# Sums of a recurrent scan from two rounded matmuls, and bias products four heads at a time

## The chip, the cores and the metric

The kernel runs on one core of a Trainium2 chip. The metric is the device time of one launch in microseconds (us); a median over several runs is given. Six engines matter: TensorE (PE; its weight loads are listed as PEld), VectorE (DVE), ScalarE (ACT), GpSimd (POOL) and SyncE (SP), which issues the DMAs. Each works through its own list of instructions in order, and they meet only at semaphores.

## The reference

The model is a sequence of four blocks on x (4 batches, 256 tokens, 256 channels) with a context of 512 tokens: a Perceiver-like attention with an MLP (L0), two RWKV blocks (L1, L2), and a block of two cross attentions and an MLP (L3). The change touches the RWKV blocks and a preparation for the cross attentions that is computed during them. The recurrence of an RWKV block has 32 heads of 8 channels:

```python
def step(s, rkvw):
    r_t, k_t, v_t, w_t = rkvw
    a = k_t[..., :, None] * v_t[..., None, :]
    out = jnp.einsum('bhi,bhij->bhj', r_t, u * a + s)
    s = a + w_t[..., :, None] * s
    return (s, out)
```

In the cross attentions (16 heads of 128 channels, model width 256) the keys and values get one more row, `bias_k` and `bias_v`. Instead of a 513th key the kernel computes, ahead of time, for each head the product of the query weights with `bias_k` (a 256-vector per head), and the product of the output weights with `bias_v - bv` (also 256 per head, plus one row for the sum of the `bv`).

## The kernel before, in words

Channels lie on partitions. The recurrence is one VectorE scan over tokens for each pair (value channel j of 8, half of the channels), so a block needs 16 steps for two batches. The four batches are cut into two halves h = 0, 1 of two batches (512 columns each), and the two blocks are r = 0, 1. So there are four stretches of 16 steps: (0,0), (0,1), (1,0), (1,1).

A step `it` passes four engines. TensorE spreads channel j of the values over its head's partitions (`rwkv_spread`, L828; two matmuls of rounded fp32, the high and the low part of the values, L838). VectorE multiplies that by the keys (L1217) and scans (L1225) into one of two state tiles `SE`. GpSimd multiplies the state by the receptance into one of two tiles `RS` (L1863). TensorE sums the product over the head's channels with a matrix that also takes the mean off, accumulating eight steps in one PSUM bank (`rwkv_reduce`, L841; a plain fp32 matmul, L850, which the trace lists as two records). Two waits close the ring: the product of step `it` waits for the sum of step `it - 2` (the `RS` tile), and the scan of step `it` waits for the product of step `it - 2` (the `SE` tile).

What else a stretch does is written out by hand in `places()` (L101). Each stretch has 33 places, two for a step, and at the end of a place every engine runs its share of zero or more named parts: those ahead of the next half's scan (`before_steps`) or those behind the last half's (`after_steps`). All engines go through the same list, so the list is the order of each queue. At an even place TensorE does the spread of the next step and the sum of the step two back; VectorE does the product with the keys at the even place and the scan at the odd one; GpSimd its product at the odd one. ScalarE has nothing to do in a step; it only runs parts. Behind a scan follow `g0` (ScalarE copies and squares the centred sums out of two PSUM banks, four instructions, two of which wait for the first eight steps only), `g1` (group means and standard deviations), `g2`, `wo`, `x1`, the second norm `n2a` to `n2c`, `shift0`, and the feed-forward `fk`, `fr`, `fv`, `x2`.

For h = 0 the preparation of the cross attentions stands among these parts: `pk0` to `pk3` (`prep_keys`, L731, in PSUM bank 1) and `pv0` to `pv3` (`prep_values`, L744, in bank 3), four heads in each part. The weights of all 16 heads lie in the tile `PREP` (2 MB), which SyncE fills with the query weights, refills with the output weights once `pk3` is done, and so on for the second layer. A key product has weights of 128 columns and a moving operand of one column (L740); 32 of them per layer, 64 records. A value product has 17 weight columns and 256 moving ones (L752); 16 per layer, 32 records, all into the same 17 partitions. The part `wo` uses bank 1 next and waits for the copy of the key products; `fr` does so with bank 3 and the values.

In the first attention (`by_values`, L690, matmul at L701) the kernel already has matmuls of 32 weight columns that write to four groups of 32 partitions in turn.

## Time and profile before

| | |
|---|---|
| time, median of 3 runs | 2064.91 us (2062.64 to 2065.93) |
| time of the profiled execution | 2065.35 us |
| span of the profile | 2063.4 us |
| mean granted TensorE clock | 0.955 of full speed |
| busy: PE, PEld, DVE, ACT, POOL | 1867.3, 1407.4, 1403.7, 943.5, 525.7 us |
| the four scans | 464 to 803 us |
| the serial rest of the second RWKV block | 803 to 845 us |

The span is the time between the first and the last instruction of the profiled execution, and the time around it (2 us) is the launch's. A matmul's record includes its fill and drain, so records of back-to-back matmuls overlap; the distance of their starts is what one costs. "Busy" counts overlapped time once. PEclk is the granted clock as a share of 2.4 GHz; 0.50 is 1.2 GHz.

### The profile page before, as it was taken

The page shows a single profiled execution, that of the slowest core. Times are in us where ns is not written, and L with a number is a line of the kernel's source. Part 1 is how long each engine was busy: PE and PEld are TensorE (multiplying, and loading weights), DVE is VectorE, ACT ScalarE, POOL GpSimd, SP SyncE. Part 2 cuts the span into 40 slices and gives each one's busy share as a digit, 9 for nine tenths or more (in the row PEclk, how much of TensorE's full clock was granted, in tenths as well). Part 3 has the DMA queues.
Part 4 walks back from the last instruction along what each step waited for, and adds up shares of the span by engine and source line. Part 5 has one row for each costly group of instructions (what it writes and reads, how often), then busy time and mean ns, then how long its engine had stood idle before and what let it go on. Part 6 is the DMA issues. An engine that isn't in the chain of part 4 may idle for free.

```text
span 2063.4 us, 30981 instructions
## 1 busy us (share of the span) xinstructions
PE 1867.3 (90%) x10184; PEld 1407.4 (68%) x10184; DVE 1403.7 (68%) x3122; ACT 943.5 (46%) x2035; POOL 525.7 (25%) x948
## 2 busy tenths in 40 slices
PE   7888898988987897599999999996999999999969
PEld 4545455633543454488888988885888889888846
DVE  6566574048867676458887887875587878788740
ACT  2444454231223233345555555553455556555531
POOL 3000001002212121124343343422243433334210
PEclk9999999998999999699999999998899999999989
DMA  3000002020110011100000000000000000000010
GB/s 135 16 1 16 1 2 102 1 101 0 41 41 1 0 41 41 31 9 21 14 20 8 20 18 15 10 14 18 8 19 17 20 8 20 17 16 10 1 41 21
DMA packets 18506, 48.41 MB, mean 23 GB/s; under 512 B 2292, under 2 KB 8823, under 8 KB 16631
## 3 DMA queue, kind: packets, MB, share of 16 engines
q1 hardware_dynamic: 18424, 47.33, 6.9%
q8 instruction: 49, 0.80, 0.2%
q14 instruction: 33, 0.27, 0.0%
HBM read 46.21 MB, written 1.05 MB: 23 GB/s over the span
## 4 chain that ended last, share of the span: by engine, by line
PE 50%; DVE 6%; issue 3%; ACT 3%; DVEq 0%; ACTq 0%
PE psum L944 39%; PE psum L981 5%; PE psum L601 1%; PE psum L593 1%; ACT arena L1678 1%; DVE a_probs_low L1434 1%; DVE small L1383 1%; PE psum L1068 1%; PE psum L1045 1%; PE psum L901 0%; DVE x_by_token L1408 0%; DVE arena L1116 0%; PE psum L580 0%; PE psum L1046 0%; DVE small L1395 0%
## 5 line engine op out<-in xcount | busy, mean ns | idle before, releaser
L1772 POOL TENSOR_TENSOR arena<-arena,small 128x32 f32<-128x32 f32 x256 | 61.4, 240 | 708.8 <-DVE small L1395 708.8
L1678 ACT ACTIVATE arena<-psum,small 128x512 f32<-128x512 f32 x256 | 175.6, 686 | 135.9 <-DVE small L1389 132.4
L944 PE MATMUL psum<-a_probs_high,a_values_high 128*128 128x256 f32 x512 | 147.6, 288 | 36.0 <-issue 21.5
L1383 DVE TENSOR_REDUCE small<-psum 128x1 f32<-128x512 f32 x256 | 174.4, 681 | 3.7 <-PE psum L944 3.7
L1434 DVE TENSOR_TENSOR a_probs_low<-psum,a_probs_high 128x512 fp32r<-128x512 f32 x256 | 176.2, 689 | 1.0 <-ACT a_probs_high L1702 1.0
L1773 POOL TENSOR_SCALAR arena<-arena,small 128x480 f32<-128x480 f32 x256 | 170.9, 668 | 0.0
L1669 ACT ACTIVATE a_keys_high<-psum,arena 128x512 fp32r<-128x512 f32 x128 | 88.1, 688 | 163.8 <-PE psum L944 163.8
L1863 POOL TENSOR_TENSOR arena<-arena 128x512 f32<-128x512 f32 x64 | 80.2, 1253 | 300.8 <-DVE arena L1225 208.0
L981 PE MATMUL psum<-selections,arena 128*128 128x128 f32 x1024 | 154.4, 274 | 0.0
L1702 ACT ACTIVATE a_probs_high<-psum 128x512 fp32r<-128x512 f32 x256 | 151.5, 592 | 2.5 <-PE psum L981 0.7
L944 PE MATMUL psum<-a_value_weights_high,ctx_high 128*128 128x256 f32 x512 | 144.6, 282 | 0.4 <-DVE a_queries_low L1364 0.4
L944 PE MATMUL psum<-a_probs_low,a_values_high 128*128 128x256 f32 x512 | 144.1, 281 | 0.0
L944 PE MATMUL psum<-a_probs_high,a_values_low 128*128 128x256 f32 x512 | 143.9, 281 | 0.0
L944 PE MATMUL psum<-a_value_weights_high,ctx_low 128*128 128x256 f32 x512 | 143.3, 280 | 0.0
L944 PE MATMUL psum<-a_value_weights_low,ctx_high 128*128 128x256 f32 x512 | 142.9, 279 | 0.0
L1544 ACT ACTIVATE arena<-psum 128x512 f32<-128x512 f32 x192 | 112.8, 597 | 65.1 <-PE psum L687 62.7
L1667 ACT ACTIVATE a_values_high<-psum 128x512 fp32r<-128x512 f32 x128 | 76.6, 598 | 135.7 <-PE psum L944 135.7
L981 PEld LDWEIGHTS psum<-selections,arena 128*128 128x128 f32 x1024 | 122.7, 141 | 13.2 <-issue 0.2
L944 PEld LDWEIGHTS psum<-a_probs_high,a_values_high 128*128 128x128 f32 x512 | 96.3, 188 | 47.9 <-issue 45.5
L1364 DVE SCALAR_TENSOR_TENSOR a_keys_low<-psum,arena,a_keys_high 128x512 fp32r<-128x512 f32 x128 | 95.9, 749 | 48.3 <-ACT a_keys_high L1669 47.9
L944 PE MATMUL psum<-ctx_high,a_weights_high 128*128 128x512 f32 x256 | 103.2, 403 | 11.5 <-DVE a_rows_low L1353 11.1
L1401 DVE TENSOR_TENSOR a_heads_low<-psum,a_heads_high 128x256 fp32r<-128x256 f32 x128 | 54.3, 425 | 86.0 <-ACT a_heads_high L1683 86.0
(251 smaller groups left out, 5046.1 us busy)
## 6 DMA issues: line engine op xcount, KB each, us to landing
arena<-in_wp SPq DMA_DIRECT2D x32, 257.0 KB, 2.6
arena<-in_w SPq DMA_DIRECT2D x4, 1024.0 KB, 5.9
ctx_by_channel<-in_wqt SPq DMA_DIRECT2D x2, 2048.0 KB, 11.2
ctx_by_channel<-in_wof SPq DMA_DIRECT2D x2, 2048.0 KB, 8.1
arena<-in_wo SPq DMA_DIRECT2D x32, 128.0 KB, 2.0
arena<-in_wv SPq DMA_DIRECT2D x16, 256.0 KB, 2.7
rwkv_weights<-in_rw SPq DMA_DIRECT2D x1, 3040.0 KB, 9.8
arena<-in_rw SPq DMA_DIRECT2D x1, 3040.0 KB, 9.9
```

The costliest lines, as they stand in the source:

```text
L944: ins = mm(out, x[u], y[v], start=k == 0 and j == 0, stop=k == len(lhsTs) - 1 and j == len(PARTS) - 1)
L981: ins = pe.transpose(PS[:, T_BANKS[n % 2], k * P:(k + 1) * P], P3[:, n % 4, k * P:(k + 1) * P], IDENT)
L1364: ins = dve.scalar_tensor_tensor(dst, bank, WB[p][:, WHICH[what]:WHICH[what] + 1], high.bitcast(F32), ALU.add, ALU.subtract)
L1383: dve.tensor_reduce(small(0, n, p), PS[:, n % 2, :], AX.X, ALU.max).then_inc(a_mx, 1)
L1434: dve.tensor_tensor(PT3[n // 2 % 2][1][:, :, cols], PS[:, T_BANKS[n % 2], :].rearrange("p (k n) -> p k n", k=KT3), PT3[n // 2 % 2][0][:, : ...
L1544: A(PT0[c % 4][:, r, :], PS[:, 4 + t % 2, :], ACT.Exp, scale=1.0 / D0).then_inc(p_exp, 1)
L1667: ins = A(dst, bank.rearrange("p (k n) -> p k n", k=2), ACT.Copy)
L1669: ins = A(dst, bank, ACT.Identity, bias=WB[p][:, WHICH[what]:WHICH[what] + 1])
L1678: A(P3[:, n % 4, :], PS[:, n % 2, :], ACT.Exp, bias=small(1, n, p), scale=SCALE3, accum_out=small(2, n, p)).then_inc(a_exp, 1)
L1702: A(PT3[n // 2 % 2][0][:, :, (n % 2) * P:(n % 2 + 1) * P], PS[:, T_BANKS[n % 2], :].rearrange("p (k n) -> p k n", k=KT3), ACT.Copy).then_i ...
L1773: pool.tensor_scalar(row[:, LEAD:], row[:, LEAD:], rec, 1.0, ALU.mult, ALU.mult).then_inc(a_p, 1)
L1863: pool.tensor_tensor(by_batch(H.RS[it % 2]), H.SE[it % 2][:, :, 0:T], by_batch(H.RC[:, ct, :]), ALU.mult).then_inc(r_rs[h], 1)
```

## The change

There are two edits.

*The sums of a step.* The product in `RS` is split in two: ScalarE copies it to a rounded-fp32 tile `RSH`, GpSimd subtracts that from `RS` into the rounded tile `RSL`, and TensorE sums both with a rounded copy of the selection matrix. So ScalarE gets an instruction at each even place, GpSimd one more, and TensorE's sum of step `it - 2` moves from place 2 it to place 2 it + 1; the last two sums are made at place 32. The product of step `it` now waits for the subtraction of step `it - 2` in place of the sum. `RSH` lies where `Z` was, `RSL` where the first mixed tile was, which is also where `g0` writes the centred sums: all four instructions of `g0` now wait for the last sum. One more semaphore is made free by counting the bonus products on another.

*The products with the biases.* `pk0` makes all 16 key products of a layer, as 16 matmuls with 32 weight columns (the bias of the head in one of them, zeros in the others, prepared by GpSimd in a "strip") and 256 moving columns, in four groups of 32 partitions. ScalarE copies the sum (`pk1`), TensorE transposes it in two halves (`pk2`), ScalarE copies the result (`pk3`). `pv0` does the same with the values; ScalarE copies the sum (`pv1`), and one fp32 matmul adds the four groups (`pv2`), copied by `pv3`. GpSimd fills the strips at `g0` of h = 0, ahead of its first product of the stretch. SyncE may refill `PREP` behind `pk0`.

```diff
@@ Half
+            self.RSH, self.RSL = (nc.alloc_sbuf_tensor_at(f"r_rs_{name}{h}", [P, 2 * HN], F32R, offset=arena_at + 4 * at)[:, :]
+                                  .rearrange("p (k n) -> p k n", k=2) for name, at in (("high", at_z), ("low", at_x5)))
...
@@ sync
-                    sp.wait_ge(a_gp, a + 1)
+                    sp.wait_ge(a_gp, 2 * a + 1)
                     sp.dma_start(PREP, d[f"l3_{a + 1}"]["wof"]).then_inc(ld_prep, 16)
...
@@ tensor
+            def by_group(bank, strip, a):
+                for m in range(H3 // 4):
+                    for j in range(4):
+                        ins = mm(PS[32 * j:32 * j + 32, bank, 0:E], strip[:, 4 * m + j, :], PREP[:, 4 * m + j, :],
+                                 start=m == 0, stop=m == H3 // 4 - 1)
+                return ins
...
             def prep_keys(a, part):
                 if part == 0:
                     pe.wait_ge(ld_prep, 32 * a + 16)
                     pe.wait_ge(r_sq[0], CT * a + CT)
+                    pe.wait_ge(a_dv, 2 * a + 3)
+                    by_group(1, KEY_STRIP, a).then_inc(a_gp, 1)
+                elif part == 2:
+                    pe.wait_ge(a_g, 2 * a + 1)
+                    for ct in range(CT):
+                        pe.transpose(PS[:, 1, ct * P:(ct + 1) * P], KEY_SUM[:, ct * P:(ct + 1) * P], IDENT)
+                    mm(PS[0:32, 1, E:E + H3], ONES32[:, :], QK[a], start=True, stop=True).then_inc(a_gp, 1)
...
@@ rwkv_reduce
-                pe.wait_ge(r_rs[h], STEPS * r + it + 1)
-                mm(bank, RED[:, j, :], H.RS[it % 2], start=False, stop=j == S8 - 1).then_inc(r_red[h], 1)
+                pe.wait_ge(r_rsl[h], STEPS * r + it + 1)
+                mm(bank, RED_R[:, j, :], H.RSH[:, it % 2, :], start=False, stop=False)
+                mm(bank, RED_R[:, j, :], H.RSL[:, it % 2, :], start=False, stop=j == S8 - 1).then_inc(r_red[h], 1)
@@ rwkv_step of tensor
-                if not odd and it > 1:
+                if odd and it > 1:
                     rwkv_reduce(r, h, it - 2)
                 if it == STEPS:
+                    rwkv_reduce(r, h, it - 2)
                     rwkv_reduce(r, h, it - 1)
@@ scalar
                 elif name == "g0":
                     for ct in range(CT):
-                        act.wait_ge(r_red[h], STEPS * r + 8 * ct + 8)
+                        act.wait_ge(r_red[h], STEPS * (r + 1))
...
+            def rwkv_step(r, h, place):
+                it, odd = divmod(place, 2)
+                if odd or it == 0:
+                    return
+                H, it = HALVES[h], it - 1
+                act.wait_ge(r_rs[h], STEPS * r + it + 1)
+                if it >= 2:
+                    act.wait_ge(r_red[h], STEPS * r + it - 1)
+                elif it == 0:
+                    act.wait_ge(r_unit[h], 11 * (r + 1))
+                A(H.RSH[:, it % 2, :], H.RS[it % 2], ACT.Copy).then_inc(r_rsh[h], 1)
@@ gpsimd, rwkv_step
                     if not odd:
+                        if it > 0:
+                            last = it - 1
+                            pool.wait_ge(r_rsh[h], STEPS * r + last + 1)
+                            pool.tensor_tensor(H.RSL[:, last % 2, :], H.RS[last % 2], H.RSH[:, last % 2, :].bitcast(F32), ALU.subtract)\
+                                .then_inc(r_rsl[h], 1)
                         return
...
                     if it >= 2:
-                        pool.wait_ge(r_red[h], STEPS * r + it - 1)
+                        pool.wait_ge(r_rsl[h], STEPS * r + it - 1)
...
@@ gpsimd, parts
+                        elif name == "g0" and h == 0:
+                            ins = pool.memset(strips[:, 0:2 * 512], 0.0).then_inc(a_one, 1)
+                            pool.wait_ge(a_one, 6 + r + 1)
...
```

## Rows read from the trace of the kernel before

**Rows 1.** Busy time of each engine in five stretches; first row: columns

```profile
core 0: us, PE busy (x) PEld busy (x) DVE busy (x) ACT busy (x) POOL busy (x), PEclk, DMA share, GB/s
464.00:532.00 68.00, 61.63 (x147) 27.43 (x148) 61.20 (x89) 15.40 (x24) 21.18 (x18) 0.90 0.00 0
532.00:640.00 108.00, 98.43 (x319) 52.28 (x320) 75.31 (x134) 31.86 (x51) 20.19 (x18) 0.94 0.11 39
640.00:738.00 98.00, 81.55 (x216) 40.36 (x215) 71.91 (x131) 30.41 (x46) 19.31 (x18) 0.93 0.00 1
738.00:803.00 65.00, 61.65 (x237) 38.01 (x237) 52.48 (x90) 15.86 (x26) 19.73 (x16) 0.92 0.19 65
803.00:845.00 42.00, 23.53 (x69) 14.43 (x67) 17.09 (x44) 14.47 (x22) 0.00 (x0) 0.80 0.00 0
```

**Rows 2.** Waits of GpSimd from 464 to 803 us

```profile
POOL arena L1863 <- DVE arena L1225: 208.0, 41, 48.7
POOL arena L1863 <- PE psum L850: 92.8, 22, 8.5
```

**Rows 3.** Timeline of TensorE: start us, us, instruction, count

```profile
529.33 1.88 PE L850 MATMUL psum<-arena,selections 128*128 128x512 f32 x4
...
533.08 0.39 PE L838 MATMUL psum<-r_v_low,spread 128*128 128x512 f32 x1
...
533.31 0.40 PE L838 MATMUL psum<-r_v_high,spread 128*128 128x512 f32 x1
...
535.96 3.63 PE L740 MATMUL psum<-channel_vectors,ctx_by_channel 128*128 128x1 f32 x32
...
543.39 3.92 PE L740 MATMUL psum<-channel_vectors,ctx_by_channel 128*128 128x1 f32 x32
...
565.67 5.35 PE L752 MATMUL psum<-ctx_by_channel,bias_value_less 128*17 128x256 f32 x24
```

**Rows 4.** Lines 1606 and 1863: duration in ns, least, median, most

```profile
L1606 ACT ACTIVATE r_v_high<-arena x8: 621/622/623, 457.2 to 731.5; 128x512 fp32r<-128x512 f32 x8
...
L1863 POOL TENSOR_TENSOR arena<-arena x64: 1087/1260/2096, 466.8 to 798.2; 128x512 f32<-128x512 f32 x64
```

**Rows 5.** Timeline at the end of the first scan, GpSimd and TensorE

```profile
530.50 1.33 POOL L1863 TENSOR_TENSOR arena<-arena 128x512 f32<-128x512 f32 x1 [2.48 <-PE psum L850]
...
531.89 1.12 PE L850 MATMUL psum<-arena,selections 128*128 128x512 f32 x2 [0.68 <-POOL arena L1863]
```

**Rows 6.** Two scans, a product of GpSimd; all scans of 464 to 532

```profile
492.19 1.23 DVE L1225 TENSOR_TENSOR_SCAN arena<-arena 128x514 f32<-128x514 f32 x1
...
494.16 1.69 DVE L1225 TENSOR_TENSOR_SCAN arena<-arena 128x514 f32<-128x514 f32 x1
...
493.50 1.26 POOL L1863 TENSOR_TENSOR arena<-arena 128x512 f32<-128x512 f32 x1 [2.02 <-DVE arena L1225]
...
L1225 DVE TENSOR_TENSOR_SCAN arena<-arena 128x514 f32<-128x514 f32 x16 | 23.4, 1461 | 1.8 <-issue 0.4
```

**Rows 7.** Timeline of TensorE in the first attention, line 701

```profile
245.76 1.07 PE L701 MATMUL psum<-arena 128*32 128x256 f32 x16
```

**Rows 8.** Two stretches (columns of group 1), and TensorE's timeline in the first

```profile
547.00:553.00 6.00, 6.00 (x15) 4.19 (x16) 0.42 (x1) 1.53 (x3) 1.09 (x1) 0.50 0.75 262
...
752.00:761.00 9.00, 9.00 (x27) 6.46 (x27) 7.43 (x9) 1.53 (x3) 2.19 (x2) 0.50 0.34 93
...
550.18 5.21 PE L894 MATMUL psum<-rwkv_weights,arena 128*128 128x256 f32 x16
```

**Rows 9.** Timeline of TensorE: group means (L881), last feed-forward product (L922)

```profile
533.77 1.88 PE L881 MATMUL psum<-arena,selections 128*128 128x512 f32 x4
...
581.91 3.62 PE L922 MATMUL psum<-rwkv_weights,arena 128*128 128x256 f32 x16
...
641.83 1.88 PE L881 MATMUL psum<-arena,selections 128*128 128x512 f32 x4
...
679.31 3.62 PE L922 MATMUL psum<-rwkv_weights,arena 128*128 128x256 f32 x16
```

More of the change, by code:

```diff
@@ L140 @@
 CVEC += [(f"l3_{n}", 2) for n in ("ln1_w", "ln1_b", "ln2_w", "ln2_b", "lnm_w", "lnm_b")]
-CVEC += [("l3_b1", 8)] + [(f"{_n}{_k}", 16) for _k in (1, 2) for _n in ("bias_v", "bv", "bias_k", "bq")] + [("eps6", 1), ("eps5", 1)]
+CVEC += [("l3_b1", 8)] + [(f"{_n}{_k}", 16) for _k in (1, 2) for _n in ("bias_v", "bv", "bias_k", "bq")] + [("group", 17), ("eps6", 1), ("eps5", 1)]
 CAT, _at = {}, 0
@@ L180, in build @@
     REP, RED, ONES8, MEAN8, CENTER, IDENT = SEL[:, 0:8], SEL[:, 8:16], SEL[:, 16], SEL[:, 17], SEL[:, 18], SEL[:, 19]
-    REP_R = nc.alloc_sbuf_tensor_at("spread", [P, S8 * P], F32R, offset=sel_at)[:, :].rearrange("p (k m) -> p k m", k=S8)
+    REP_R, RED_R = (nc.alloc_sbuf_tensor_at(name, [P, S8 * P], F32R, offset=sel_at + 4 * k * S8 * P)[:, :].rearrange("p (k m) -> p k m", k=S8)
+                    for k, name in enumerate(("spread", "reduce")))
     crow_at = -(-nc.sbuf_base // 32) * 32
@@ L287, in __init__ @@
             self.XX = c1(CT * HN, "p (c n) -> p c n", c=CT)
+            at_z = c1.at
             self.Z = c1(2 * HN, "p (k n) -> p k n", k=2)
@@ L308, in build @@
     RW = [RWA[:, :], RWB]
+    strips = ARENA[:, HALVES[0].at_states:HALVES[0].at_states + 3 * 512]
+    KEY_STRIP, VALUE_STRIP = (strips[:, 512 * k:512 * k + 512].rearrange("p (h m) -> p h m", m=32) for k in range(2))
+    KEY_SUM, VALUE_SUM = (strips[:, 1024 + 256 * k:1280 + 256 * k] for k in range(2))
     def half_bank(h, k):
@@ L733, in prep_keys @@
                     pe.wait_ge(ld_prep, 32 * a + 16)
-                    pe.wait_ge(a_dv, a + 1)
                     pe.wait_ge(r_sq[0], CT * a + CT)
-                for h in range(H3 // PK_PARTS * part, H3 // PK_PARTS * (part + 1)):
-                    bias_k = CV[:, CAT[f"bias_k{a + 1}"] + h:CAT[f"bias_k{a + 1}"] + h + 1]
+                    pe.wait_ge(a_dv, 2 * a + 3)
+                    by_group(1, KEY_STRIP, a).then_inc(a_gp, 1)
+                elif part == 2:
+                    pe.wait_ge(a_g, 2 * a + 1)
                     for ct in range(CT):
-                        mm(PS[:, 1, ct * H3 + h:ct * H3 + h + 1], PREP[:, h, ct * P:(ct + 1) * P], bias_k, start=True, stop=True)
-                if part == PK_PARTS - 1:
-                    mm(PS[0:32, 1, CT * H3:(CT + 1) * H3], ONES32[:, :], QK[a], start=True, stop=True).then_inc(a_gp, 1)
+                        pe.transpose(PS[:, 1, ct * P:(ct + 1) * P], KEY_SUM[:, ct * P:(ct + 1) * P], IDENT)
+                    mm(PS[0:32, 1, E:E + H3], ONES32[:, :], QK[a], start=True, stop=True).then_inc(a_gp, 1)
             def prep_values(a, part):
@@ L746, in prep_values @@
                     pe.wait_ge(ld_prep, 32 * a + 32)
+                    pe.wait_ge(r_x[0], NT * a + HT)
+                    pe.wait_ge(a_dv, 2 * a + 4)
+                    by_group(3, VALUE_STRIP, a).then_inc(a_bvp, 1)
+                elif part == 2:
                     pe.wait_ge(ld_bo, 16 * (a + 1))
-                    pe.wait_ge(r_x[0], NT * a + HT)
-                DVH = DV[a].rearrange("p (h k) -> p h k", k=17)
-                for h in range(H3 // PK_PARTS * part, H3 // PK_PARTS * (part + 1)):
-                    mm(PS[0:17, 3, 0:E], DVH[:, h, :], PREP[:, h, :], start=h == 0, stop=False)
-                if part == PK_PARTS - 1:
+                    pe.wait_ge(a_bv, 2 * a + 1)
+                    mm(PS[0:17, 3, 0:E], CV[:, CAT["group"]:CAT["group"] + 17], VALUE_SUM, start=True, stop=False)
                     mm(PS[0:17, 3, 0:E], LAST17, BO[a], start=False, stop=True).then_inc(a_bvp, 1)
@@ L1639, in rwkv_part @@
                         A(H.RR[:, i, :], half_bank(h, 2 + i % 2)[:, 0:E], ACT.Sigmoid).then_inc(r_act[h], 1)
+            def rwkv_step(r, h, place):
[9 more added lines that the diff above has]
+                A(H.RSH[:, it % 2, :], H.RS[it % 2], ACT.Copy).then_inc(r_rsh[h], 1)
             def rwkv():
-                for _, parts in PLACES:
+                for step, parts in PLACES:
+                    if step:
+                        rwkv_step(*step)
                     for part in parts:
@@ L1877, in _ @@
                             ins.then_inc(r_we0[h], 1)
+                        elif name == "g0" and h == 0:
+                            ins = pool.memset(strips[:, 0:2 * 512], 0.0).then_inc(a_one, 1)
+                            pool.wait_ge(a_one, 6 + r + 1)
+                            at = CAT[f"bias_k{r + 1}"]
+                            for m in range(H3 // 4):
+                                ins = pool.tensor_tensor(KEY_STRIP[:, 4 * m:4 * m + 4, m], CV[:, at + 4 * m:at + 4 * m + 4],
+                                                         ONE[:, 0:1].broadcast_to([P, 4]), ALU.mult)
+                            ins.then_inc(a_dv, 1)
+                            pool.tensor_scalar(VALUE_STRIP[:, :, 0:17], DV[r].rearrange("p (h k) -> p h k", k=17), 1.0, 1.0,
+                                               ALU.mult, ALU.mult).then_inc(a_dv, 1)
             if stop >= 3:
@@ L1967, in layout @@
     put("q_b", cols(f["L0_xattn_q_b"][None]))
+    put("group", (np.arange(P)[:, None] % 32 == np.arange(17)[None]) * 1.0)
     put("k_b", cols(kv_b[:, :, 0]))
```

44 lines of the change are left out of this document (26 added, 18 removed).

## The prediction

> **What bounds the kernel now.** The change touches only the stage between the first and the last attention, 464 to 845 us of the span. I read the busy time by stretch first [rows 1]: the four scans take 68, 108, 98 and 65 us, and I call them A, B, C and D; behind D stand 42 us of serial work. TensorE is busy for 61.6, 98.4, 81.6 and 61.7 us of them, so it looks like the bound, but VectorE, which runs the scan itself, is busy for 61.2, 75.3, 71.9 and 52.5. In A VectorE has only 6.8 us to give, in D 12.5; only in B and C (33 and 26 us) is there room. So however much TensorE work goes, A and D can't shrink by more than their VectorE idle time. Second, the waits of GpSimd [rows 2]: its product waits 208 us for the scan (that is order) and 92.8 us for a sum of TensorE; TensorE stands behind GpSimd, not the other way. This is what lets a longer way from product to sum be hidden.
>
> By a rule of the Trainium skill (Perfetto Trace Analysis, Identifying the Most-Contended Engine) the busy time of matmuls is no good measure of how near TensorE is to its limit, and the busy share of weight loads is a better one. By that measure TensorE in A stands at 27.4 of 68 us [rows 1], and time freed on it there would be worth nothing; that is the second rival below.
>
> **The sums of a step.** Before, a step's sum is one fp32 matmul of 512 columns, two records. Four such records in a row took 1.88 us with the tail of the last [rows 3]; 24 records of 256 columns took 5.35, .22 each, so a 512-column record is .43 and a sum .86. The rounded matmuls of the spread start .23 apart (533.08, 533.31) [rows 3], so two cost .46. TensorE gets back .40 a step, 64 x .40 = 25.6 us, 6.4 in each stretch.
> What is added: a ScalarE copy 128x512 to the rounded type, .62 (the same form stands in [rows 4]), and a GpSimd subtraction of two 128x512 tiles. The trace has none of that size; the nearest row is the product itself, 1.09 at the least, 1.26 in the middle, 2.10 at the most [rows 4]; I take 1.25, the ends stay for the range. A sum that came .06 after its product (531.83 to 531.89 [rows 5]) now comes .62 + 1.25 and three handovers of about .07 later, 2.1 us. Within a stretch the sum is also issued one place later, and TensorE was the late one [rows 2], so I cost this at nothing there; if that cover went, it would be 2.1 us a step.
> It counts in two places. First, GpSimd's loop: product, copy on ScalarE, subtraction, next product, all in order, 1.25 + .62 + 1.25 + 3 x .07 = 3.3 us a step, 53 us for 16. A and D give it 68 and 65. It fits with 15 and 12 us to spare, and ScalarE's other work (15.4 and 15.9 us there [rows 1]) stands in the same queue ahead of the copies: what waits behind a copy that waits for its product are the evictions of matmul results and the table loads of that place, and TensorE waits for those. Second, at the end of a stretch: TensorE does the last two sums before the next spread. There the 2.1 us less two shorter sums (.8) stay: 1.3 at the end of A, where the sum was on time [rows 5]. At the ends of B, C and D TensorE itself was late, and I take nothing.
> GpSimd's other price is VectorE's time. A scan alone took 1.23; one that ran while .6 us of a GpSimd product was left took 1.69 [rows 6]. Over A the 16 scans average 1.461 [rows 6], 16 x .23 = 3.7 us lost to 21.2 us of GpSimd. Subtractions double GpSimd's time, so I take 3.7 us more in A and D, where VectorE is nearly full, and 2 to 2.5 in B and C, where steps are further apart. Bounds: nothing, if they fall beside the spread product, which reads PSUM, and 15 us a stretch, if three quarters (.46 of .6) of 20 us were lost.
> One more: the tile of the low parts is where the centred sums are written later, so ScalarE starts those four evictions after the last sum, not two of them eight steps before: two more of about .6, 1.2 us. It is bare only behind D; elsewhere the spreads of the next scan come first.
>
> **The products with the biases.** Per layer 64 one-column records took 3.63 + 3.92 = 7.55 us, the 32 of values 7.1 at the rate of 24 in 5.35 [rows 3], together 14.7. The first attention has the new form already, 32 weight columns into four partition groups: 16 records of 256 columns took 1.07 us [rows 7], where one after another they would be 3.5; with the last one's tail 32 take 1.9. Keys also get two transposes and values one fp32 matmul, each under .5; 2.3 + 2.4 = 4.7 us a layer. TensorE gets back 10 us in B and 10 in D.
> The Trainium skill (TensorE: Matmul & The Clock Gate, Part 3: Packing small matmuls) gives 2.38 times for three column tiles at once. An estimate from that figure, at the same efficiency for four (3.2 times), makes 32 records 2.2 us; by the row they are 1.9. The four products would differ by 1.2 us in all; the row has the form itself, so it decides.
> The one-column products also leave a slow clock behind: from 547 to 553 and 752 to 761 the granted clock is .50, 1.2 GHz [rows 8], though TensorE is busy; in the first of these 16 records took 5.21 us [rows 8], where .22 each makes 3.5. I take this as part of the price of the keys.
> On the path: B and C do the same work but for these products and the place at which they start. From the group means to the last product of the feed-forward B takes 581.91 - 533.77 = 48.1 us, C 679.31 - 641.83 = 37.5 [rows 9]. The 10.6 between are what 14.7 us of products, slow clock included, cost. At 4.7 in place of 14.7 it is 3.4. TensorE now waits for the copied sum before it transposes, and ScalarE has a copy of a step in front of that: I take .75 twice. Gain 10.6 - 3.4 - 1.5 = 5.7. The strips are filled by GpSimd, a fill and five small operations, I take 2.5 us from the size of its other rows; they lie between two stretches, ahead of the first product, and hold back nothing else; if they were late, TensorE would wait as long ahead of the keys.
>
> **The sum.** A: of 6.4 us given back VectorE can use half its idle 6.8, 3.4; less 3.7: .3 slower. End of A: 1.3 slower. B: 5.7, and of the sums, half on the chain as TensorE is not always the last, 3.2; less 2.5: 6.4 faster. C: 3.2 less 2: 1.2 faster. D: TensorE drops to 61.7 - 6.4 - 10 = 45, VectorE rises to 56.2, GpSimd's loop needs 3 us until its first product, 53, and about 5 for ScalarE's own blocks (table loads ahead of a copy): 61 of 65, 4 faster; behind it 1.2 slower. All: -.3 - 1.3 + 6.4 + 1.2 + 4 - 1.2 = 8.8 us faster. The profiled execution took 2065.35, of it 2063.4 span; its median is 2064.91, .4 less. 2064.9 - 8.8 = **2056 us**. This kernel's runs lie within 2062.64 to 2065.93, so .2%, about 4 us, is the least that can be told from no change.
>
> **The rivals.** (1) GpSimd's loop becomes the bound in A and D. For it: every queue here is in order, and the copies share ScalarE with parts that wait for TensorE. Against it: 15 and 12 us to spare. It decides from 68 / 16 = 4.25 us a step in A, 4.06 in D. At 4.7 a step, that is if a copy stands 1.4 us behind other work on average, 16 steps need 75: A +7, D with 3 us ahead +13, B and C gain nothing from the sums and pay their 4.5 of contention, B keeps its 5.7: 7 + 13 + 1.3 + 1.2 + 4.5 - 5.7 = 21 slower, 2086; at 4.3 a step A +1 and D +7 give 2074. The nearer end is the likelier, and I take 2075 for this case. (2) The freed TensorE time is worth little: VectorE and the chain of dependent parts set all four stretches, as the 12.5 us of D and the 6.8 of A suggest, and contention eats it. Then the sums just pay for the contention, and B's 5.7 and the end costs stay: 5.7 - 1.3 - 1.2 = 3.2, 2062. (3) TensorE's time comes back nearly whole, because the slow clock goes too and contention falls beside PSUM reads: A 4, B 10 + 6.4, C 5, D 10 less ends 2.5: 33 faster, 2032. For it: TensorE busy 98 of 108 in B; against it VectorE's idle time in A and D. (4) The change doesn't do what it says: the four tiles run one after another in this place, 32 x .22 = 7.0 us for each where it was 7.55 and 7.1, so without B's 5.7 the sum is 3.1 faster, 2062.
>
> **Chances.** My forecast .50 (2046 to 2060), rival 3 .12, rival 2 and rival 4 together .20 (.17 and .03), rival 1 .18. So faster .62, same .20, slower .18. The likeliest's own range is 2046 to 2060; to leave out no more than 2 in 10 it must reach half into rivals 1 and 3: 2038 to 2073.
>
> **What would show it.** Right: two records of about .23 spacing per sum; bias products in under 2.5 us a layer and a clock of 2.4 GHz behind them; B shorter by 5 us or more; A within 3 us of 68; GpSimd busy twice as long, and its waits for TensorE gone but waits for ScalarE's copy in their place. Wrong: TensorE waiting in the sum for GpSimd's subtraction inside a stretch, scans above 1.7 us on average, copies on ScalarE that start over 1.4 us after their products, or time moved after 845 us, where nothing is changed.

## The result, and the profile after

The changed kernel takes 2107.46 us (median of 4 runs, 2106.88 to 2107.58), the kernel before beside it 2063.77. The ratio is 1.0207, with an interval of 1.0192 to 1.0223: **2.1% slower**, where I had forecast 8.8 us faster and a range that ended at 2073.

The busy time by stretch of the changed kernel, the cuts lying near the same events as in [rows 1] (the columns are those of its first row):

```profile
464.00:546.00 82.00, 63.66 (x150) 29.61 (x151) 71.67 (x90) 24.29 (x39) 46.62 (x39) 0.82 0.00 0
546.00:657.00 111.00, 87.58 (x291) 44.35 (x290) 85.17 (x133) 42.61 (x70) 43.53 (x36) 0.88 0.11 38
657.00:768.00 111.00, 80.27 (x217) 43.07 (x216) 82.75 (x132) 39.53 (x61) 41.33 (x34) 0.85 0.00 0
768.00:843.00 75.00, 52.71 (x206) 31.21 (x205) 63.75 (x88) 25.27 (x44) 45.56 (x38) 0.80 0.16 56
843.00:886.00 43.00, 24.45 (x70) 14.54 (x68) 16.81 (x44) 15.46 (x24) 0.00 (x0) 0.72 0.00 1
```

All four stretches are longer, by 14, 3, 13 and 10 us against [rows 1]. VectorE is given the same instructions (3122 in both) and is busy about 10 us longer in each, and TensorE's granted clock is lower in every stretch: .80 to .88 where it was .90 to .94. GpSimd's busy time more than doubled, from 80.4 to 177.0 us; the subtractions are 93.6 of it.

The waits of the changed kernel from 464 to 843 us, GpSimd's two and TensorE's first:

```profile
POOL r_rs_low L1907 <- ACT r_rs_high L1683: 125.7, 63, 9.3
POOL arena L1915 <- DVE arena L1249: 120.6, 28, 47.9
...
PE psum L872 <- POOL r_rs_low L1907: 25.0, 16, 2.6
```

In [rows 2] GpSimd waited 92.8 us for TensorE. Now it never does; it waits for ScalarE's copy (L1683), and TensorE waits for GpSimd's subtraction (L1907).

Where VectorE's 42 us are: groups of its instructions in the four scans, five rows of the kernel before, then five of the changed one (line, operation, tiles, count | busy us, mean ns of one | idle before):

```profile
L1225 DVE TENSOR_TENSOR_SCAN arena<-arena 128x514 f32<-128x514 f32 x64 | 89.4, 1397 | 5.1 <-issue 0.4
...
L1274 DVE SCALAR_TENSOR_TENSOR arena<-psum,channel_vectors,arena 128x512 f32<-128x512 f32 x30 | 21.6, 739 | 20.7 <-PE psum L793 20.2
L1279 DVE TENSOR_TENSOR arena<-arena 128x512 f32<-128x512 f32 x30 | 19.6, 692 | 0.0
L1238 DVE SCALAR_TENSOR_TENSOR arena<-arena,channel_vectors 128x512 f32<-128x512 f32 x18 | 13.5, 804 | 0.2
L1215 DVE COPY arena<-start_states 128x2 f32<-128x2 f32 x63 | 12.9, 205 | 0.0
```

```profile
L1249 DVE TENSOR_TENSOR_SCAN arena<-arena 128x514 f32<-128x514 f32 x64 | 89.2, 1393 | 6.3 <-POOL arena L1915 1.3 <-issue 0.4
...
L1239 DVE COPY arena<-start_states 128x2 f32<-128x2 f32 x63 | 28.1, 446 | 0.0
L1303 DVE TENSOR_TENSOR arena<-arena 128x512 f32<-128x512 f32 x30 | 25.0, 872 | 0.0
L1298 DVE SCALAR_TENSOR_TENSOR arena<-psum,channel_vectors,arena 128x512 f32<-128x512 f32 x30 | 21.6, 740 | 18.5 <-PE psum L815 18.0
L1262 DVE SCALAR_TENSOR_TENSOR arena<-arena,channel_vectors 128x512 f32<-128x512 f32 x18 | 18.3, 1070 | 0.2
```

The scans, from which I had taken the price, did not lengthen in sum. The smallest instruction did, a copy of 128x2 start states ahead of each scan: 15 us in all. The additions of two tiles in SBUF (L1303, L1262) pay 10 more, and smaller groups, all but a little of them on tiles in SBUF, the other 17; the operation that reads PSUM (L1298) pays nothing.

How a copy of two columns comes to 1.2 us stands in the changed kernel's timeline (start us, us, instruction), VectorE's and then GpSimd's:

```profile
494.30 1.23 DVE L1239 COPY arena<-start_states 128x2 f32<-128x2 f32 x1
...
497.35 0.14 DVE L1239 COPY arena<-start_states 128x2 f32<-128x2 f32 x1
...
494.07 1.43 POOL L1907 TENSOR_TENSOR r_rs_low<-arena,r_rs_high 128x512 fp32r<-128x512 f32 x1 [0.85 <-ACT r_rs_high L1683]
```

The first copy ends at 495.53, the subtraction at 495.50; beside nothing it takes .14. So the copy was held until GpSimd's whole instruction was over. The Trainium skill (SBUF — State Buffer, SBUF: two separate sides) says so: VectorE and GpSimd share one pair of ports, locked for the whole instruction of whoever starts first, and the other waits altogether. By that section it holds for VectorE's operations with two inputs in SBUF, against a GpSimd instruction that reads SBUF, and for those in a two-port mode, which an fp32 copy from SBUF to SBUF enters. The trace agrees: 19 of the 63 copies are held, each until .02 to .03 us after GpSimd's end, and L1298, with one of its two tiles in PSUM, never.

A scan is held in the same way, if a GpSimd instruction is running as it starts: 24 of the 64 were before (.60 us of GpSimd's instruction left on average, 1.68 us for the scan), 28 are now (.52 left, 1.61). A scan that starts first takes 1.23 us, whatever GpSimd starts beside it. So twice the GpSimd work held the scans no longer in sum, but it held what else stands in VectorE's queue.

### The profile page after: what moved, and what is told of

The parts are those of the page before. It is cut to its first block, busy times and chain, and to the rows that moved or that the text cites. A ratio compares the mean times of both kernels' runs of the same rounds, so it can differ in the third digit from the quotient of the medians.

```text
span 2105.6 us, 31073 instructions
## 1 busy us (share of the span) xinstructions
PE 1851.5 (88%) x10128; PEld 1400.1 (66%) x10128; DVE 1445.7 (69%) x3122; ACT 982.7 (47%) x2103; POOL 623.1 (30%) x1025
## 4 chain that ended last, share of the span: by engine, by line
PE 50%; DVE 6%; issue 3%; ACT 3%; POOL 0%; DVEq 0%; ACTq 0%
PE psum L968 39%; PE psum L1005 5%; PE psum L606 1%; PE psum L614 1%; ACT arena L1724 1%; DVE a_probs_low L1458 1%; DVE small L1407 1%; PE psum L925 1%; PE psum L1069 1%; DVE x_by_token L1432 0%; DVE arena L1140 0%; PE psum L1092 0%; PE psum L593 0%; PE psum L1070 0%; DVE small L1419 0%
## 5 line engine op out<-in xcount | busy, mean ns | idle before, releaser
L1568 ACT ACTIVATE arena<-psum 128x512 f32<-128x512 f32 x192 | 112.9, 597 | 65.2 <-PE psum L700 62.8
L1907 POOL TENSOR_TENSOR r_rs_low<-arena,r_rs_high 128x512 fp32r<-128x512 f32 x64 | 93.6, 1463 | 125.7 <-ACT r_rs_high L1683 125.7
## 6 DMA issues: line engine op xcount, KB each, us to landing
arena<-in_rw SPq DMA_DIRECT2D x1, 3040.0 KB, 10.2
```

The lines of the kernel that those rows point to most:

```text
L1568: A(PT0[c % 4][:, r, :], PS[:, 4 + t % 2, :], ACT.Exp, scale=1.0 / D0).then_inc(p_exp, 1)
L1907: pool.tensor_tensor(H.RSL[:, last % 2, :], H.RS[last % 2], H.RSH[:, last % 2, :].bitcast(F32), ALU.subtract)\
```

## The experiments

The theories, as the traces left them: (1) GpSimd's subtractions lengthen VectorE's instructions, and that is the loss; (2) the loss is the ring of product, ScalarE's copy, subtraction and next product, in which copies stand behind other work; (3) the bias products cost more than they give.

Medians of the kernel before, beside these runs, were 2063.8 to 2066.1. For stretches I use one cut, which every kernel has: A, B and C from the first product with the keys of a stretch to that of the next, D to the end of the last scan, and "behind" from there to the last of the squares of the centred sums. The kernel before has A 68.9, B 107.0, C 98.8, D 54.9, behind 10.2; the changed one 81.9, 110.3, 111.1, 62.8, 14.6.

**The two edits apart.** *Bias products alone*: the changed kernel with

```diff
-                mm(bank, RED_R[:, j, :], H.RSH[:, it % 2, :], start=False, stop=False)
-                mm(bank, RED_R[:, j, :], H.RSL[:, it % 2, :], start=False, stop=j == S8 - 1).then_inc(r_red[h], 1)
+                mm(bank, RED[:, j, :], H.RS[it % 2], start=False, stop=j == S8 - 1).then_inc(r_red[h], 1)
```

and without copy, subtraction, the later place of the sum and the later start of `g0`. *Sums alone* is the kernel before with just these.

> Only the edit of the bias products is made; the sums of a step are fp32 as before. Theory 1 (the sums' edit loses its time on VectorE, whose instructions GpSimd's subtractions lengthen) and theory 2 (it loses it in the ring product, ScalarE's copy, subtraction, next product, because the copies stand behind other work in ScalarE's queue) both put the whole loss on the sums: 2052 to 2060 us, with VectorE's busy time in the four scans within 3 us of before. Theory 3 (the bias products cost more than they give, by the strips, the transposes and the waits for ScalarE's copies of the sums): 2067 us or more, and stretches B and D longer than before.

> Only the edit of the sums is made; the bias products are as before. Theories 1 and 2: the whole loss and the gain that the bias products covered, 2110 to 2120 us; A about 81 us long, D 76 or more, VectorE's busy time in the four scans some 40 us above before. Theory 3: under 2095 us, most of the loss being elsewhere.

Bias products alone: **2053.15 us, ratio .9943 (.9926 to .9960), faster** by 11.9; B 100.0, D 50.8, the others as before. Sums alone: 2114.12, 1.0242 (1.0219 to 1.0264), 49 slower; A 82.0, B 120.5, C 111.2, D 62.9, behind 14.5. So the whole loss lies in the sums, and theory 3 falls. But D is 62.9 with the old bias products and 62.8 with the new: the 4 us that these gave in D are lost in the changed kernel.

**The sums' parts, each by itself on the kernel before.**

```diff
+                            pool.tensor_tensor(H.RSH[:, last % 2, :], H.RC[:, last // S8, :], H.KC[:, last // S8, :], ALU.subtract)
```

> The kernel before with one GpSimd subtraction of two 128x512 tiles more in each step; nothing uses its result, and only the first writing of the centred sums waits for it. TensorE's sums and ScalarE's queue are as before. Theory 1: VectorE's busy time in the four scans rises by 30 to 43 us, and since VectorE is nearly full in A and D the time rises by 20 to 40 us, 2085 to 2105. Theory 2: VectorE may get busier, but the time stays within 6 us of before, 2058 to 2070, as the ring has no copy in it.

```diff
+                A(H.RSH[:, it % 2, :], H.RS[it % 2], ACT.Copy).then_inc(r_rsh[h], 1)
...
+                        pool.wait_ge(r_rsh[h], STEPS * r + it - 1)
```

> The kernel before with one ScalarE copy of the step's product more in each step, in the place where the change has it; GpSimd's product two steps later waits for it, and nothing else uses it. No subtraction. Theory 1: VectorE's busy time as before and the time within 5 us of before, 2060 to 2070. Theory 2: the copies stand behind other work and hold up GpSimd and what is behind them on ScalarE, 15 to 40 us more, 2080 to 2105.

```diff
-                mm(bank, RED[:, j, :], H.RS[it % 2], start=False, stop=j == S8 - 1).then_inc(r_red[h], 1)
+                mm(bank, RED_R[:, j, :], H.RSH[:, it % 2, :], start=False, stop=False)
+                mm(bank, RED_R[:, j, :], H.RSH[:, it % 2, :], start=False, stop=j == S8 - 1).then_inc(r_red[h], 1)
...
-                    pool.tensor_tensor(by_batch(H.RS[it % 2]), H.SE[it % 2][:, :, 0:T], by_batch(H.RC[:, ct, :]), ALU.mult).then_inc(r_rs[h], 1)
+                    pool.tensor_tensor(by_batch(H.RSH[:, it % 2, :]), H.SE[it % 2][:, :, 0:T], by_batch(H.RC[:, ct, :]), ALU.mult).then_inc(r_rs[h], 1)
```

> The kernel before with TensorE's gain of the new sums alone: GpSimd writes the product in the rounded type, and the sum is two rounded matmuls of it, at the old place, with no copy and no subtraction. Left out are the low parts (the high ones are added twice). TensorE gets back 25.6 us, of which the prediction counted 3.4 + 3.2 + 3.2 + 2 us or so: 2050 to 2055. If freed TensorE time is worth nothing: 2062 to 2067. If it comes back whole: 2040 or less.

*The unused subtraction*: 2096.62, 1.0147 (1.0128 to 1.0167), 31.6 slower, as theory 1 said, though no instruction waits for its result inside a stretch. VectorE's busy time rose by 35.3 us (1403.7 to 1439.0). A 77.2, B 115.6, C 105.9, D 60.8: the loss is as large in B and C, where VectorE idled for more than a quarter of the time, as in A. By stretch VectorE is busy 8.5, 8.3, 7.8 and 10.7 us longer, and the stretches are 8.3, 8.6, 7.1 and 5.9 longer. A rival is that GpSimd's product now stands behind the subtraction in its queue. The trace speaks against it: from the end of a scan to the start of its product it is 1.27 us on average in A, where it was 1.26 (B 1.27 and 1.14, C .42 and .52, D 1.02 and .95). Something else is in this run, though: ScalarE's `g1` waits for the last subtraction of the stretch before, and with that wait ahead of it its table is loaded 2.4 us after the start of C where it was .1, and TensorE's `wo` comes 1.8 later. Up to that much of the loss in C, and perhaps as much in B, comes from the place of that wait; A has none, and there the loss is VectorE's 8.5. Two windows of this kernel, its A and its B, and VectorE's small copies:

```profile
464.00:541.00 77.00, 64.50 (x149) 28.40 (x149) 69.97 (x91) 16.60 (x26) 49.66 (x34) 0.88 0.00 1
541.00:656.00 115.00, 102.97 (x315) 54.23 (x314) 82.91 (x132) 30.95 (x49) 45.35 (x34) 0.88 0.10 37
...
L1221 DVE COPY arena<-start_states 128x2 f32<-128x2 f32 x63 | 27.5, 436 | 0.0
```

TensorE, which got no work, is busy for 103 us in B where it was 97.4: its granted clock fell from .94 to .88. So a VectorE that takes longer goes with a TensorE that works longer at the lower clock.

*The copy*: 2072.55, 1.0039 (1.0021 to 1.0057), 7.5 slower, between the two theories, and not where theory 2 looked: A and D are unchanged (68.9, 55.0), C takes 103.8. ScalarE's timeline at the start of C, of this kernel and then of the kernel before:

```profile
646.33 0.63 ACT L1657 ACTIVATE r_rs_high<-arena 128x512 fp32r<-128x512 f32 x1 [3.42 <-POOL arena L1884]
646.98 1.28 ACT L1624 ACT_TABLE_LOAD   x1
648.27 1.26 ACT L1624 ACTIVATE arena<-psum,channel_vectors 128x512 f32<-128x512 f32 x2
```

```profile
640.58 1.28 ACT L1618 ACT_TABLE_LOAD   x1
642.88 0.69 ACT L1618 ACTIVATE arena<-psum,channel_vectors 128x512 f32<-128x512 f32 x1 [1.02 <-PE psum L881]
```

Before, the table for `g1` of the half just scanned was loaded as soon as its squares were done. Now the copy of the next stretch's first step stands ahead of it and waits 3.4 us for a product that GpSimd hasn't made. TensorE's `wo` then starts 11.6 us after the start of C, where it was 8.8 (again this kernel, then the kernel before):

```profile
654.43 6.30 PE L900 MATMUL psum<-rwkv_weights,arena 128*128 128x256 f32 x16 [6.22 <-DVE arena L1307]
```

```profile
649.33 5.21 PE L894 MATMUL psum<-rwkv_weights,arena 128*128 128x256 f32 x16 [3.44 <-DVE arena L1301]
```

At the start of D the table comes as late (4.1 us after it, where it was .1) and that costs nothing: there `wo` stands behind the products with the biases and starts 22.7 us after the start of D in both.

*TensorE's gain alone*: 2062.91, .9989 (.9980 to .9999), 2.8 faster, less than the .2% that I called telling. A is 65.6, 3.3 shorter, and behind D it is 8.1, 2.1 shorter; B, C and D are 108.6, 99.9 and 55.9, not shorter at all. B of the kernel before and of this one:

```profile
534.00:640.00 106.00, 96.43 (x313) 50.97 (x312) 74.35 (x132) 30.91 (x50) 20.19 (x18) 0.94 0.11 40
```

```profile
530.00:639.00 109.00, 96.74 (x320) 57.28 (x318) 75.27 (x133) 32.69 (x51) 18.91 (x18) 0.87 0.11 39
```

By the prediction's .40 a step there are 6.4 us less of work in B and the engine is busy for 96 us all the same: the granted clock went from .94 to .87. From 464 to 845 us the clock stood at the lower of its two levels for 68 us before and for 109 here, and from 464 to 885 in the changed kernel for 147.

**The narrow form of theory 1.** Only VectorE's small copy is changed, so that it reads PSUM:

```diff
-                    chain.link(dve.tensor_copy(AE[:, :, 0], S0[:, ct, j, H.batches]))
                     dve.wait_ge(r_rep[h], STEPS * r + it + 1)
+                    chain.link(dve.scalar_tensor_tensor(AE[:, :, 0], by_batch(half_bank(h, 2 + it % 2))[:, :, 0], 0.0, S0[:, ct, j, H.batches],
+                                                        ALU.mult, ALU.add))
```

> The changed kernel with VectorE's copy of a step's start state (128x2) made by an operation that also reads PSUM, behind the wait for the spread. Theory 1, in its narrow form: these small copies are held until GpSimd's instruction ends and so carry 15 of the 42 us that VectorE lost; their sum falls from 28 to about 13 us and the time by 6 to 15 us, 2092 to 2102. If the ring through ScalarE sets A and D, VectorE only waits more: 2104 to 2110 us.

> The kernel before with the unused subtraction, and with VectorE's start-state copy made beside PSUM. If the unused subtraction costs by VectorE's time, this gives back the 15 us that the small copies were held, as far as VectorE sets the pace: 2080 to 2090 us, VectorE's busy time 15 to 18 us below that of the unused subtraction alone. If it costs because GpSimd's product now stands behind it: 2092 to 2099, whatever VectorE's busy time.

> The bias products alone, with the start-state copy that also reads PSUM. Theory 1: the copies sum 13 us before, 4 of them held by GpSimd's product; beside PSUM none is held, a gain of up to 4 us, against a copy that now stands behind the wait for the spread, .15 to .2 us a step where VectorE is the late one: 2050 to 2060 us, no clear change from the bias products alone. If holding by GpSimd was no cost, or PSUM makes the small operation dearer: 2060 us or more.

In all three the small copies are held no longer. In the changed kernel they now sum 9.2 us:

```profile
L1240 DVE SCALAR_TENSOR_TENSOR arena<-psum,start_states 128x2 f32<-128x2 f32 x64 | 9.2, 144 | 21.2 <-PE psum L860 21.2
```

The changed kernel so altered takes 2104.64, 2.8 less, with VectorE 15.7 us less busy (1430.0): what it no longer spends it waits, as the expectation's second reading has it. With the unused subtraction the same edit takes 10.2 us off VectorE (1428.8), not 15, and gives 5.6 of 31.6 back (2091.01, between the two readings): 3 to 4 in A and B each, almost none in C and D; in A VectorE is 2.9 us less busy and the stretch 3.1 shorter. On the bias products alone it gives nothing (2056.28). The edit also puts the small copy behind the wait for the spread, which may cost it part of the gain. So the holding is real and the small copies are its largest single item, but not the larger part of the time. In A of the changed kernel VectorE is 4.4 us less busy and the stretch only .5 shorter: there something else holds the time too.

**Without the low parts.** The sum takes the high part alone, and there is no subtraction:

```diff
-                pe.wait_ge(r_rsl[h], STEPS * r + it + 1)
-                mm(bank, RED_R[:, j, :], H.RSH[:, it % 2, :], start=False, stop=False)
-                mm(bank, RED_R[:, j, :], H.RSL[:, it % 2, :], start=False, stop=j == S8 - 1).then_inc(r_red[h], 1)
+                pe.wait_ge(r_rsh[h], STEPS * r + it + 1)
+                mm(bank, RED_R[:, j, :], H.RSH[:, it % 2, :], start=False, stop=j == S8 - 1).then_inc(r_red[h], 1)
```

> The changed kernel without the low parts: ScalarE's copy and the later place of the sum stay, GpSimd's subtraction goes, and a sum is one rounded matmul of the high parts. Left out are the low parts of the products. If the subtraction costs by VectorE's time and by lengthening the ring, the time falls to that of the bias products alone plus ScalarE's copy, less what TensorE's shorter sums are worth, 2053 + 7 - (0 to 20): 2040 to 2060 us. If the loss lay in ScalarE's queue and the late place of the sum, most of it stays: 2075 us or more.

2057.01: 50 us less than the changed kernel, and 3.9 above the bias products alone, although TensorE has 40 us (64 x .63) less to do than with those. One matmul a step goes with the subtraction here, but freed TensorE time was worth 2.8 us above: the subtraction and what hangs on it are the loss.

**The links of the chain cut one by one.** First the sum no longer waits for the subtraction; then the subtraction no longer waits for the copy; then the subtraction is moved behind the next product; then both links are cut:

```diff
-                pe.wait_ge(r_rsl[h], STEPS * r + it + 1)
+                pe.wait_ge(r_rsh[h], STEPS * r + it + 1)
...
-                mm(bank, RED_R[:, j, :], H.RSL[:, it % 2, :], start=False, stop=j == S8 - 1).then_inc(r_red[h], 1)
+                mm(bank, RED_R[:, j, :], H.RSH[:, it % 2, :], start=False, stop=j == S8 - 1).then_inc(r_red[h], 1)
```

> The changed kernel with the subtraction made as before, behind ScalarE's copy and ahead of GpSimd's next product, but TensorE's sum waits only for the copy and adds the high part twice: the low parts are left out. Bias products, the copy alone, the subtraction alone and TensorE's shorter sums gave -12, +7.5, +31.6 and -3 us, 2089 together; the changed kernel is 18 above that. If these 18 are TensorE's waits for the low part, this kernel takes 2085 to 2094 us. If they are GpSimd's loop (the next product stands behind a subtraction that waits for ScalarE's copy), nothing is gained: 2100 to 2108.

```diff
-                            pool.wait_ge(r_rsh[h], STEPS * r + last + 1)
-                            pool.tensor_tensor(H.RSL[:, last % 2, :], H.RS[last % 2], H.RSH[:, last % 2, :].bitcast(F32), ALU.subtract)\
+                            pool.wait_ge(r_rs[h], STEPS * r + last + 1)
+                            pool.tensor_tensor(H.RSL[:, last % 2, :], H.RS[last % 2], H.RC[:, last // S8, :], ALU.subtract)\
```

> The changed kernel with a subtraction that doesn't wait for ScalarE's copy, as it subtracts another tile (the low parts are not the right ones); the sum waits for the copy and for it. GpSimd's loop is then product and subtraction alone. If the 18 us above the sum of the parts are that loop, 2085 to 2094 us. If they come from the sum's later place and TensorE's waits for the second of two results, 2098 to 2108.

```diff
                     pool.tensor_tensor(by_batch(H.RS[it % 2]), H.SE[it % 2][:, :, 0:T], by_batch(H.RC[:, ct, :]), ALU.mult).then_inc(r_rs[h], 1)
+                    if it > 0:
+                        low(it - 1)
```

> The changed kernel with GpSimd's subtraction of a step moved behind the next step's product, so that no product stands behind a subtraction that waits for ScalarE; the sum of a step gets its low part about one product, 1.3 to 1.5 us, later. Same results. If GpSimd's loop costs the 18 us: 2090 to 2100 us. If TensorE's waits for the low part do: 2108 to 2125, and TensorE's waits for the subtraction grow above the 25 us of the changed kernel.

> The changed kernel with both links cut: the subtraction takes another tile and doesn't wait for the copy, and the sum waits for the copy alone and adds the high part twice (the low parts are left out). Cutting either gave 7.5 and 4 us. If the links cost independently of each other, 2094 to 2097 us; if each hides behind the other, less: 2085 to 2092; if both relieve the same wait, 2099 to 2102.

2099.99, 2103.34, 2102.93 and 2100.08 us: 7.5, 4.1, 4.5 and 7.4 less than the changed kernel. None reaches the 2085 to 2094 that would have made one link the cause of the 18 us left over. With the first, A falls from 81.9 to 77.4, the 77.2 of the unused subtraction. The waits say why: TensorE's in A, of the changed kernel, and of the one whose sum doesn't wait for the subtraction:

```profile
PE psum L872 <- POOL r_rs_low L1907: 11.6, 7, 2.6
```

```profile
PE psum L872 <- ACT r_rs_high L1685: 5.9, 4, 2.5
```

Cutting the second link as well gains nothing more: A is 77.4 to 77.8 with either cut and with both, so both relieve the same wait there. B is 114.3 and 114.7 us where the subtraction doesn't wait for the copy, 4 longer than in the changed kernel; the cause of that stays open. Behind the next product, the subtraction makes TensorE wait 40.1 us for it in place of 25.0, as foretold, and yet the time falls by 4.5, most of it in C (107.7): neither of the two readings came true.

**All the work, unchained.** The bias products with the unused subtraction, and then with the copy too:

> The bias products alone with the unused subtraction of two 128x512 tiles in each step. If the two simply add up, -12 and +31.6: 2084 to 2087 us, and D (to its last scan) is 4 us shorter than with the unused subtraction on the kernel before, 56.7. If VectorE, stretched by the subtraction, fills D, the 4 us of the bias products are not given back there: D stays at 60 to 61 and the time is 2088 to 2091.

> As the one with bias products and unused subtraction, and a ScalarE copy of the product in each step, for which the product two steps later waits. So all work of the change on VectorE, ScalarE and GpSimd is there, but nothing of it is chained: the subtraction doesn't wait for the copy, nor the fp32 sum for either. If the price is work alone, the 7.5 us of the copy come on top and the time is within 5 us of the changed kernel's 2107 less the 4.5 that TensorE waits in A, 2098 to 2107. If the chain product, copy, subtraction, sum costs another 10: 2089 to 2097.

2091.67 and 2095.15 us. In the first D is not 4 us shorter than with the subtraction alone (60.8) but 62.9, that of the changed kernel: my second reading, and 2 us worse than it. Its row, beside D of the bias products alone:

```profile
758.00:821.00 63.00, 45.12 (x176) 22.61 (x174) 58.88 (x77) 12.57 (x20) 46.63 (x35) 0.86 0.18 67
```

```profile
732.00:783.00 51.00, 40.34 (x176) 20.68 (x174) 47.64 (x77) 12.79 (x20) 21.03 (x21) 0.97 0.23 83
```

VectorE went from 47.6 to 58.9 us and fills the stretch; TensorE, with the same 176 records, takes 45 us in place of 40 at a clock of .86 in place of .97. That settles D. The second kernel falls where the chain costs about another 10 (12.3 here).

So the kernels make a ladder in which each step adds one thing to the last: bias products 2053.2; + a subtraction that nobody reads 2091.7 (+38.5); + a copy that only GpSimd's ring reads 2095.2 (+3.5); + the rounded sums at their later place, the four late evictions of `g0`, and everything else of the change but the two links 2100.1 (+4.9); + the links 2107.5 (+7.4). The last three steps are known only roughly. Summed over A to "behind", the profiled executions give 328.8, 368.4, 369.1, 376.8 and 380.7 us, steps of 39.6, .7, 7.7 and 3.9; what differs from the times lies outside the stretches, where next to nothing was changed, and the four runs with both links cut lie between 2098.1 and 2107.0. In either account the subtraction is the bulk, and the copy costs less than the 7.5 that it costs alone: in C, where it cost 5.0, it costs nothing now (106.3 with it, 106.2 without). There VectorE's work is longer, and `g1` was already late without it; which of the two covers the copy isn't shown.

## Why the prediction was wrong

- **VectorE's contention with GpSimd: the step that failed.** I took 3.7 us in A and D, 2 to 2.5 in B and C, 12 in all. VectorE lost 10 us in each stretch, 42 in all, and the unread subtraction alone cost 31.6 us on the kernel before and 38.5 beside the bias products. My upper bound, 15 a stretch, held it. The mechanism was right and the term too small by a factor of three to four: it was taken from the scans alone [rows 6], and scans didn't lengthen in sum (89.4 to 89.2). The operations that did, copies and two-tile additions in SBUF, stood in the same view of the kernel before; the copies' mean of .205, where one alone takes .14, was there to be read (four of the 63 took about 1 us, beside GpSimd's products).
- **"Only in B and C is there room."** I let VectorE's idle time stand for slack. The unused subtraction cost 8.6 and 7.1 us in B and C, with about 32 and 26 us of VectorE idle: its parts there lie in one chain with TensorE's.
- **TensorE's freed time**, counted at 3.4 in A, 3.2 each in B and C and part of D's 4. Alone it gave 3.3 in A, as forecast, 2.1 behind D, and nothing in B, C and D, where the granted clock was lower (.87 for .94 in B) and the engine no less busy. I named the slow clock only as part of the price of the bias products. The second rival, that freed TensorE time is worth little, is right in its result. The rule of the Trainium skill (Perfetto Trace Analysis, Identifying the Most-Contended Engine) fits the total, 25.6 us less work worth 2.8, but not the place: by weight loads A had the most room, 27.4 of 68 us [rows 1], and A is where most of the time came back.
- **ScalarE's copy** was costed at nothing in A, B and C, and in D at about 5 us with ScalarE's own blocks. Alone it cost 7.5, none of it in A and D, 1.9 in B and 5.0 in C: at the start of that stretch the first copy waits for a product while the last half's `g1` stands behind it.
- **The longer way from product to sum**, costed at nothing in a stretch, as by [rows 2] TensorE was the later of the two, and at 2.1 us a step if that cover went. It went in seven steps of A (11.6 us of waiting, 4.5 us of time). The subtraction, taken at 1.25 us, took 1.46 on average (93.6 us for 64).
- **Behind D**: 1.2 forecast, 4.4 measured from the last scan to the last squares (10.2 to 14.6). The end of the changed kernel's timeline shows the ring run out in series, copy, subtraction, sum, eviction:

```profile
840.55 0.63 ACT L1683 ACTIVATE r_rs_high<-arena 128x512 fp32r<-128x512 f32 x1 [3.40 <-PE psum L873]
841.26 1.26 POOL L1907 TENSOR_TENSOR r_rs_low<-arena,r_rs_high 128x512 fp32r<-128x512 f32 x1 [1.52 <-ACT r_rs_high L1683]
...
842.58 0.50 PE L872 MATMUL psum<-r_rs_high,reduce 128*128 128x512 f32 x1 [1.67 <-POOL r_rs_low L1907]
...
843.35 0.60 ACT L1637 ACTIVATE arena<-psum 128x512 f32<-128x512 f32 x1 [2.17 <-PE psum L873]
```

- **The bias products** came out as worked out. TensorE's timeline of the changed kernel has two rounded records .23 apart, and the 32 key products of a layer:

```profile
474.99 0.40 PE L872 MATMUL psum<-r_rs_high,reduce 128*128 128x512 f32 x1
475.22 0.39 PE L873 MATMUL psum<-r_rs_low,reduce 128*128 128x512 f32 x1
...
550.80 1.93 PE L748 MATMUL psum<-ctx_by_channel,arena 128*32 128x256 f32 x32
...
572.12 2.69 PE L748 MATMUL psum<-ctx_by_channel,arena 128*32 128x256 f32 x32
```

  The keys take 1.93 us where 1.9 was forecast; the values, partly at the lower clock, 2.69. Without the sums' edit both take 1.93, B gains 7.0 (forecast 5.7) and D 4.1. Rival 4 falls.
- **Rival 1**, GpSimd's loop as the bound in A and D, had the right sign but not the cause. A copy starts .83 us after its product in A and .56 in D on average (2.0 and 1.7 in B and C), not the 1.4 that the rival needed there, and freeing the loop of ScalarE gives 4 of the sums' 54 us. Its 2074 to 2086 were too low as they, too, carried 4.5 us of contention for B and C, where the unused subtraction alone cost 15.7.
- **The signs.** Of those for being wrong two came: TensorE waits 25.0 us for the subtraction in its sums, and copies start 2.0 and 1.7 us after their products in B and C. The one that was meant for contention, scans above 1.7 us on average, did not (1.39), as it looked at the wrong instruction.

What stays open: the 5 to 8 us between all the work unchained and the changed kernel with its links cut, which hold the later place of the sums, the late `g0` and TensorE's shorter sums together; how much of the 38.5 is VectorE's own time and how much the lower clock that comes with it, since no kernel here holds the clock still; and whether relieving VectorE and cutting the links together would give more than either, which no run tried.

The best of all kernels is that with the bias products alone, 2053.15 us, .57% below the kernel before.

## What to carry to other kernels

Work moved to GpSimd was paid on VectorE here: before moving such work, list every VectorE operation that reads and writes SBUF in that stretch, the tiny copies first, and price each from the records that overlap a GpSimd instruction, not from the largest one. Idle time is not slack: an engine that idles a quarter of a stretch can be on its chain all the time, and a run with an unused copy of the suspected work shows it directly. An instruction added to an in-order queue is priced by what stands behind it where its input is latest, here the first step of a stretch and not its middle, and by whether another engine is waiting for that: the same delay cost 5 us in C and nothing in D.

## What the runs showed of the hardware

- A 128x2 copy of VectorE took up to 1.23 us in place of .14 when a GpSimd instruction was running as it started, ending .02 to .03 us after that; 63 of them sum 28.1 us beside the subtractions and 12.9 without. The same two columns, with an operand in PSUM, take .144 each (9.2 us for 64).
- A scan of 128x514 took 1.23 us when it started before GpSimd's instruction and 1.23 plus what was left of that, less .15, when it started after; in sum the scans did not lengthen beside twice the GpSimd work (89.4 to 89.2 us). Two-input operations with one input in PSUM did not either (.739 to .740 each); additions of two SBUF tiles went from .692 to .872.
- With two rounded matmuls in place of an fp32 one in each step, TensorE's granted clock in B was .87 where it was .94, with the busy time unchanged at 96 to 97 us. Whether the smaller amount of work or the kind of matmul does it, no run tells apart.
